# Decay attention in which each pair's scores are computed twice, each time into a single pair of PSUM banks, and the filler matmuls are left out

**Profile.** How to read it: one execution, slowest core, us unless ns; L and a number is a source line. 1 busy time by engine, 2 the same in 40 slices (tenths; PEclk the granted TensorE clock), 3 DMA queues, 4 the chain that set the end, 5 groups by cost and what they waited for, 6 DMA issues and landing times. The chain is left out here.

```text
span 3262.4 us, 59842 instructions
## 1 busy us (share of the span) xinstructions
PE 2755.1 (84%) x21608; PEld 1922.6 (59%) x21812; DVE 1960.3 (60%) x3888; ACT 1513.3 (46%) x2961; POOL 1262.8 (39%) x1551
## 2 busy tenths in 40 slices
PE   7999599995699999999999487887887788778476
PEld 6988477774355555555555365655555565555365
DVE  4598377775544445444444467667767766676634
ACT  1243166664232233323332257656666666666442
POOL 5363144443100000000000257656656665665371
PEclk9999599997799999999999659778768777787587
DMA  1010000000000000000000000000000000000002
GB/s 42 24 41 20 7 2 2 2 2 25 1 1 0 0 0 0 0 0 0 0 0 0 22 1 1 1 1 1 1 1 2 1 1 1 1 2 1 4 1 52
DMA packets 31576, 21.60 MB, mean 7 GB/s; under 512 B 24553, under 2 KB 28649, under 8 KB 31364
## 3 DMA queue, kind: packets, MB, share of 16 engines
q0 software_dynamic: 6144, 9.84, 1.3%
q1 hardware_dynamic: 25220, 8.94, 1.2%
HBM read 14.58 MB, written 4.19 MB: 6 GB/s over the span
## 5 line engine op out<-in xcount | busy, mean ns | idle before, releaser
L1245 DVE TENSOR_TENSOR prod<-c_h,act 128x512 f32<-128x512 f32 x352 | 243.4, 692 | 480.9 <-PE c_h L1097 396.8
L1177 ACT ACTIVATE act<-c_h 128x512 f32<-128x512 f32 x352 | 210.1, 597 | 655.9 <-PE c_h L1097 655.9
L1428 POOL TENSOR_TENSOR d_decay<-d_later,d_posg 128x768 f32<-128x768 f32 x128 | 232.7, 1818 | 425.6 <-DVE d_later L1827 425.6
L1124 PE MATMUL c_out<-e_w,hid 128*128 128x64 f32 x2816 | 388.8, 281 | 0.1
L1124 PEld LDWEIGHTS c_out<-e_w,hid 128*128 128x128 f32 x2816 | 340.6, 191 | 79.5 <-issue 79.3
L1071 POOL TENSOR_TENSOR x_rest<-flatT,x_hm 64x512 f32<-64x512 bf16 (+1 forms) x33 | 38.2, 1158 | 748.7 <-ACT x_hm L1157 724.7
L1469 PE MATMUL d_T<-ident,d_p 128*128 128x128 f32 x768 | 164.7, 335 | 189.5 <-ACT d_pT L1603 107.3
L1827 DVE TENSOR_TENSOR_SCAN d_later<-d_cont,d_ex 128x768 f32<-128x768 f32 x128 | 225.1, 1759 | 75.1 <-ACT d_ex L1621 75.1
L1097 PE MATMUL c_h<-x_hm,e_w_mm 128*128 128x512 bf16 x688 | 261.5, 380 | 3.8 <-ACT wT L1170 1.3
L1469 PEld LDWEIGHTS d_T<-ident,d_p 128*128 128x128 f32 x768 | 108.2, 169 | 256.8 <-issue 244.2
L1097 PE MATMUL c_h<-x_hl,e_w_lh 128*128 128x512 bf16 x658 | 249.9, 380 | 0.8
(11 more groups left out here) (356 smaller groups left out, 6323.6 us busy)
## 6 DMA issues: line engine op xcount, KB each, us to landing
out_h<-g_Y SPq DMA_DIRECT2D x8, 512.0 KB, 4.0
rows<-in_table,idx POOLq DMA_INDIRECT x128
e_w<-in_e_w SPq DMA_DIRECT2D x2, 704.0 KB
d_cont<-in_d_cont SPq DMA_DIRECT2D x1, 384.0 KB
e_w<-in_e_w SPq DMA_DIRECT2D x1, 352.0 KB
d_conv<-in_d_conv SPq DMA_DIRECT2D x1, 320.0 KB
d_wqk<-in_d_wqk SPq DMA_DIRECT2D x1, 256.0 KB
d_pos<-in_d_pos SPq DMA_DIRECT2D x1, 192.0 KB
```

Source lines behind the costliest of these rows:

```text
L1124: last = nc.tensor.matmul(bo[:, b * D:(b + 1) * D], hid[u][:, b * P:(b + 1) * P], w2[:, c, :], start=(c == 0 and b == 0), stop=(c == NCH - ...
L1177: nc.scalar.activation(act1[u][:], b1[u][:], ACT.Silu).then_inc(S["activated"], 1)
L1245: nc.vector.tensor_tensor(prod[u][:], b3[u][:], act1[u][:], ALU.mult).then_inc(S["multiplied"], 1)
L1428: pool.tensor_tensor(decay[u][:], later[u][:, 0:2 * SEG].rearrange("p (e s) -> p e s", e=2), posg[:, h:h + 2, :], ALU.mult).then_inc(U["pl ...
```

**Timings so far.**

| | before |
|---|---|
| median of 3 runs | 3248.08 us (3241.88 to 3271.4) |
| the profiled execution's own time | 3264.18 us |
| its span | 3262.4 us |
| granted TensorE clock, mean | 0.858 |
| PE busy | 2755.1 us (84%) |
| DVE busy | 1960.3 us (60%) |
| ACT busy | 1513.3 us (46%) |
| POOL busy | 1262.8 us (39%) |

**Reference program.**

```python
hid = _layernorm(low + sqrt_beta ** 2 * high + x, ln_w, ln_b)   # low: causal convolution of x, 5 taps
q, k, v = (proj(q_w, q_b), proj(k_w, k_b), proj(v_w, v_b))      # 8 heads of 8 values
scores = jnp.einsum('bhqd,bhkd->bhqk', q, k) / jnp.sqrt(jnp.float32(dk))
mask = jnp.tril(jnp.ones((s, s), bool))
p_ = jax.nn.softmax(jnp.where(mask, scores, -1e+32), axis=-1) * mask
distcum = jnp.cumsum(p_, axis=-1)
disttotal = p_.sum(-1, keepdims=True)
dist = jnp.sqrt(jnp.clip((disttotal - distcum) * pos, 0.0))     # pos: |i - j|
gamma = -jax.nn.softplus(gammas)[None]
total_effect = jnp.clip(jnp.exp(dist * gamma), 1e-05, 100000.0)
scores = jnp.where(mask, scores * total_effect, -1e+32)
p = jax.nn.softmax(scores, axis=-1)
p = p.at[:, :, 0, :].set(0.0)
out = jnp.einsum('bhqk,bhkd->bhqd', p, v)
out = out.transpose(0, 2, 1, 3).reshape(b, s, d)
return out @ out_w.T + out_b
```

**Patch.** The two alternating pairs of score banks become one pair `bS` for the first use and one pair `bR` for the second. The same matmuls are issued twice a step: the scores of step K+1 into `bS`, once step K has been shifted to SBUF, and those of step K-1 again into `bR`, once step K-2 has been weighed. The filler matmuls are left out. The transposed attention goes back into bank `bO`, not `bT`. Queries and keys are kept in three buffers, not two. VectorE multiplies decay and scores of step K-2 ahead of the scan of step K, where it multiplied those of step K-1 behind it; GpSimd and ScalarE take their parts of a step in another order.

```diff
-    KEEP_V, KEEP_P, KEEP_T = 3, 3, 8
-    WARM = 4
...
-        bS = [m_.ps(f"d_S{u}", [P, 2, 512]) for u in range(2)]
+        bS, bR = [m_.ps(f"d_{name}", [P, 2, 512]) for name in ("S", "R")]
...
                     if step_there(K - 1):
                         u = (K - 1) % 2
+                        h = 2 * ((K - 1) % PAIRS)
+                        pool.wait_ge(U["scanned"], K)
+                        if K - 1 >= 2:
+                            pool.wait_ge(U["weighed"], K - 2)
+                        pool.tensor_tensor(decay[u][:], later[u][:, 0:2 * SEG].rearrange("p (e s) -> p e s", e=2),
+                                           posg[:, h:h + 2, :], ALU.mult).then_inc(U["placed"], 1)
                         pool.wait_ge(U["inv_total"], 2 * K)
                         pool.wait_ge(U["placed"], K)
                         pool.tensor_tensor(long(decay[u]), long(decay[u]), wide(rtot[u], 1, P), ALU.mult)
                         pool.tensor_tensor(short(decay[u]), short(decay[u]), wide(rtot[u], 0, HALF), ALU.mult)\
                             .then_inc(U["scaled"], 1)
-                    if step_there(K - 2):
-                        u, w = (K - 2) % 2, (K - 2) % KEEP_P
-                        pool.wait_ge(U["max2_made"], 2 * (K - 1))
-                        pool.tensor_tensor(long(p2[w]), long(p2[w]), wide(mx2[u], 1, P), ALU.subtract)
-                        pool.tensor_tensor(short(p2[w]), short(p2[w]), wide(mx2[u], 0, HALF), ALU.subtract)\
-                            .then_inc(U["shifted2"], 1)
...
+                    if step_there(K - 2):
+                        u, w = K % 2, (K - 2) % KEEP_P
+                        pool.wait_ge(U["max2_made"], 2 * (K - 1))
+                        pool.tensor_tensor(long(p2[w]), long(p2[w]), wide(mx2[u], 1, P), ALU.subtract)
+                        pool.tensor_tensor(short(p2[w]), short(p2[w]), wide(mx2[u], 0, HALF), ALU.subtract)\
+                            .then_inc(U["shifted2"], 1)
...
-                def scores(K):
+                def scores(K, bank, made):
                     m, j = K // PAIRS, K % PAIRS
-                    u, s, c = K % 2, m % 2, j // 2
-                    if j == 0:
-                        pe.wait_ge(G["q_kept"], 2 * (m + 1))
-                        pe.wait_ge(G["k_kept"], m + 1)
-                    if K >= 2:
-                        pe.wait_ge(U["weighed"], K - 1)
+                    s, c = m % KEEP_Q, j // 2
                     for e in range(2):
-                        nc.tensor.matmul(bS[u][:, e, 0:SEG], ident_b[:], hide[:], start=True, stop=False)
+                        nc.tensor.matmul(bank[:, e, 0:SEG], ident_b[:], hide[:], start=True, stop=False)
                     for g, S in ((0, 1), (1, 1), (0, 0), (1, 0)):
                         cols = slice(g * P, (g + 1) * P) if S else slice(2 * P + g * HALF, 2 * P + (g + 1) * HALF)
                         keys = slice(g * P + (0 if S else HALF), (g + 1) * P)
                         for e in range(2):
                             r = slice(STRIP * (j % 2 * 2 + e), STRIP * (j % 2 * 2 + e) + 2 * HD)
-                            last = nc.tensor.matmul(bS[u][:, e, cols],
+                            last = nc.tensor.matmul(bank[:, e, cols],
                                                     qT[s][r, c, (2 * g + S) * P:(2 * g + S + 1) * P],
                                                     kT[s][r, c, keys], start=False, stop=(g == 1 and S == 0))
-                    last.then_inc(U["scored"], 1)
+                    last.then_inc(U[made], 1)
...
-                    if step_there(K):
-                        scores(K)
-                        if quad_there((K - 6) // 2):
-                            pe.wait_ge(Q["attT_kept"], (K - 6) // 2 + 1)
-                        for _ in range(WARM):
-                            nc.tensor.matmul(bO[:], ident_b[:], fill[:], start=True, stop=True)
                     if step_there(K - 3):
                         turn(K - 3, 0)
...
+                    if step_there(K + 1):
+                        if (K + 1) % PAIRS == 0:
+                            pe.wait_ge(G["q_kept"], 2 * ((K + 1) // PAIRS + 1))
+                            pe.wait_ge(G["k_kept"], (K + 1) // PAIRS + 1)
+                        if K >= 0:
+                            pe.wait_ge(U["shifted"], 2 * (K + 1))
+                        scores(K + 1, bS, "scored")
                     if K % 2 and quad_there(i):
                         values(i)
                     if step_there(K - 3):
                         turn(K - 3, 1)
+                    if step_there(K - 1):
+                        if K - 1 >= 1:
+                            pe.wait_ge(U["weighed"], K - 1)
+                        scores(K - 1, bR, "rescored")
...
-                        if step_there(K - 3):
-                            pe.wait_ge(U["pT_kept"], 2 * (K - 2))
-                        if i >= 1:
-                            pe.wait_ge(Q["y_made"], i)
                         for b in range(GB):
                             cols = slice(b * P, (b + 1) * P)
-                            last = nc.tensor.transpose(bT[:, cols], attT[:, cols], ident[:])
+                            last = nc.tensor.transpose(bO[:, cols], attT[:, cols], ident[:])
                         last.then_inc(Q["back"], 1)
...
+                    if step_there(K - 3):
+                        keep_turned(K - 3, 0)
+                    if step_there(K):
+                        act.wait_ge(U["shifted"], 2 * (K + 1))
+                        nc.scalar.activation(ex[K % 2][:], ex[K % 2][:], ACT.Exp).then_inc(U["exped"], 1)
                     if step_there(K - 1):
                         u = (K - 1) % 2
                         act.wait_ge(U["scaled"], K)
                         nc.scalar.activation(decay[u][:], decay[u][:], ACT.Ln, bias=1e-18).then_inc(U["log_done"], 1)
                         act.wait_ge(U["log_done"], K)
                         nc.scalar.activation(decay[u][:], decay[u][:], ACT.Exp, scale=0.5).then_inc(U["root_done"], 1)
-                    if step_there(K):
-                        act.wait_ge(U["shifted"], 2 * (K + 1))
-                        nc.scalar.activation(ex[K % 2][:], ex[K % 2][:], ACT.Exp).then_inc(U["exped"], 1)
-                    if step_there(K - 1):
-                        u = (K - 1) % 2
-                        act.wait_ge(U["root_done"], K)
-                        nc.scalar.activation(decay[u][:], decay[u][:], ACT.Exp, scale=-1.0).then_inc(U["decay_made"], 1)
-                    if step_there(K - 3):
-                        keep_turned(K - 3, 0)
-                    if step_there(K - 2):
-                        w = (K - 2) % KEEP_P
-                        act.wait_ge(U["shifted2"], K - 1)
-                        nc.scalar.activation(p2[w][:], p2[w][:], ACT.Exp).then_inc(U["exped2"], 1)
                     if j == 0:
                         n = m + 1
                         if there(n):
                             act.wait_ge(G["q_made"], n + 1)
-                            if n >= 2:
-                                act.wait_ge(U["scored"], PAIRS * (n - 1))
+                            if n >= KEEP_Q:
+                                act.wait_ge(U["rescored"], PAIRS * (n - KEEP_Q + 1))
                             for side in range(2):
-                                out = grouped(qT[n % 2][:].rearrange("p c x -> p (c x)"), P)
+                                out = grouped(qT[n % KEEP_Q][:].rearrange("p c x -> p (c x)"), P)
...
+                    if step_there(K - 1):
+                        u = (K - 1) % 2
+                        act.wait_ge(U["root_done"], K)
+                        nc.scalar.activation(decay[u][:], decay[u][:], ACT.Exp, scale=-1.0).then_inc(U["decay_made"], 1)
...
+                    if step_there(K - 2):
+                        w = (K - 2) % KEEP_P
+                        act.wait_ge(U["shifted2"], K - 1)
+                        nc.scalar.activation(p2[w][:], p2[w][:], ACT.Exp).then_inc(U["exped2"], 1)
...
                     if step_there(K):
                         u = K % 2
                         dve.wait_ge(U["scored"], K + 1)
-                        if K >= 2:
-                            dve.wait_ge(U["exped"], K - 1)
-                        nc.vector.tensor_reduce(mx[u][:, 1], long(bS[u]), AX, ALU.max).then_inc(U["max_made"], 1)
-                        nc.vector.tensor_reduce(mx[u][:, 0], short(bS[u]), AX, ALU.max).then_inc(U["max_made"], 1)
+                        nc.vector.tensor_reduce(mx[u][:, 1], long(bS), AX, ALU.max).then_inc(U["max_made"], 1)
+                        nc.vector.tensor_reduce(mx[u][:, 0], short(bS), AX, ALU.max).then_inc(U["max_made"], 1)
                         dve.wait_ge(U["max_made"], 2 * K + 1)
                         if K >= 2:
                             dve.wait_ge(U["scanned"], K - 1)
```

(65 more changed lines are left out.)

**After the run.** The kernel now needs 4.2% more time.

The changed kernel takes 3374.72 us (median of 10 runs) where the kernel before takes 3254.83 us (10 runs beside it). The ratio is 1.0417, with a 95% interval of 1.0349 to 1.0485: slower, and outside the range that was given.

The account below looks back on a forecast made before the run. It took VectorE's wait for scores, held up by a bank pair, as the bound, then TensorE. At 8.4 us a step, 0.93 us less times 128 steps is 120 us: 3248 - 120 = 3128; predicted 3125 us, range 3040 to 3225.

Parts of the forecast that it names:

- VectorE's wait for the scores is removed: Fourth stage, VectorE: first scores would be ready when VectorE comes to them, ending a wait of 127.2 us in 75 steps.
- That is worth up to 1.7 us a step: VectorE in the fourth stage: ending its wait for scores saves up to 1.7 us a step; its own work is 6.4 us.
- The fillers' removal gives TensorE 1.05 us a step back: TensorE in the fourth stage: leaving out the filler matmuls frees at least 1.05 us a step (78.8/75).
- TensorE's busy time is about 8.5 us a step at the old clock, less where fewer gaps let it rise: TensorE, fourth stage: busy time goes from 7.6 to about 8.5 us a step at clock 0.76 and 0.74, or less.
- the 2.0 us in the sum: TensorE, fourth stage: predicted cost of making the scores a second time, 1.36 + 0.64 = 2.0 us a step.
- TensorE becomes the bound: Fourth stage: TensorE would bound the step, unevenly, with convolution (3.3 us) and query projection added in each group's first step.
- The way to the slower side: no fillers, a clock under 0.75, 9.7 us of TensorE a step, 3295 us: TensorE, fourth stage: without fillers the clock drops, doubled scores run at the slow level, ending near 3295 us; chance of slower 0.08.

**Why the prediction was wrong.**

The main cause of the loss is the removal of the filler matmuls, and through it the granted clock of TensorE. In the new order, four fillers of 128 rows put back in each step, in front of the first transposes, took the kernel from 3375 to 3045 us and the stage's clock from 0.62 to 0.99. The same four with 16 rows filled TensorE's time as well (98% busy) and left the clock at 0.67 and the time at 3396 us (profiled execution; median 3435). In the old order, taking the fillers out and nothing else took it from 3247 to 3348 us and the clock from 0.78 to 0.63. Compared at like clock, the rest of the change is small: near the full level the old order takes 3089 us (eight fillers, clock 0.98) and the new one 3045 us (four fillers, 0.99); without fillers they take 3348 and 3375 us, and the intervals of their ratios to the kernel before overlap (1.025 to 1.040 and 1.035 to 1.049).

Point by point:

- *VectorE's wait for the scores is removed.* Right: between 2300 and 3000 us it fell from 127.2 us in 75 steps to 8.9 us in 67. But VectorE then waited for TensorE elsewhere, 113.4 us for the output projection and 80.3 us for the transposed attention, which it had not done before.
- *That is worth up to 1.7 us a step.* At most a quarter of it came. At near full clock the old order lasts 600/74 = 8.11 us a step (eight fillers) and the new one 600/78 = 7.69 us (four), so the whole reordering, with its doubled scores and fewer fillers, is worth 0.42 us. Half of the 1.7 us went with the clock: with eight fillers the old order's wait is 0.86 us. And the new order gives time back on GpSimd, which is busy 558.96 of 600 us there, 7.2 us a step, against 378.27/64 = 5.9 us in the kernel before.
- *The fillers' removal gives TensorE 1.05 us a step back.* This is the step that failed, in its sign. The fillers were priced as work alone. They carried the clock: without them the other matmuls took longer, a transpose 394 ns for 328, and the removal alone cost 101 us in the old order.
- *TensorE's busy time is about 8.5 us a step at the old clock, less where fewer gaps let it rise.* It was 551.99/56 = 9.9 us; the second scores took 2.35 us for the 2.0 us in the sum, and the rest of the excess is the other matmuls at the lower clock. The gaps did shrink, from 19% of the stage to 8%, and the clock fell all the same. The belief that fewer gaps can only raise the clock was the error behind it. With the gap filled by 16-row matmuls TensorE was 98% busy at a clock of 0.67; with 15% idle, but the second scoring made of 128-row matmuls, it had 0.97. The doubled scores are sixteen matmuls of 16 rows, like the fillers that did not hold the clock; that these f32 matmuls act on it in the same way is argued from that, with one sign for it: leaving them out raised the clock from 0.62 to 0.70.
- *TensorE becomes the bound.* Right, at 92% busy; with the clock restored it shares that with GpSimd (96% and 93%).
- *The way to the slower side: no fillers, a clock under 0.75, 9.7 us of TensorE a step, 3295 us.* That is what happened, with 9.9 us for 9.7. It was given a chance of 0.08. Its time was 80 us too low, as it took TensorE's busy time for the whole step, which lasted 10.5 us (1331.2 us for 127 steps from the first scan to the last). Nothing in the rows of before had tied the clock to gaps, and the kernel before carried four matmuls a step whose only effect could be on TensorE itself; that should have weighed for this way.

The doubled scoring has a price too: without fillers, leaving its sixteen matmuls out gave 3181 us, 194 us less than with them and less than the kernel before. So in the new order the loss needed both, the missing fillers and the doubled scores; putting the fillers back is worth more (330 us against 194), and with them the same doubled work stands inside 3045 us. How much of the 194 us is work and how much is clock (0.70 against 0.62) no run separates: a kernel with fillers and without the sixteen matmuls was not tried.

The Trainium skill, "TensorE: Matmul & The Clock Gate", section "What's actually happening", has the slow level as the default, left when TensorE has lately been busy. The two levels show here (1.11 and 1.97 us for the same matmuls). The traces agree with the levels, but busy time alone does not decide here: 98% busy with 16-row fillers had 0.67, 85% busy with 128-row matmuls in place of the second scores had 0.97, and the changed kernel had 0.50 over 12.5 us in which TensorE was busy throughout. There the measurement decides.

Open is what exactly the clock responds to: these runs separate 16 rows from 128 at equal count, type and columns, and no more than that.

**What to carry to other kernels.**

Before taking out matmuls whose results are unused, or adding many of few rows, read the granted clock of that stage; here a low clock in a stage where TensorE was nearly always busy came from the kind of its matmuls, not from its gaps. Price such fillers by a run with none and one with twice as many: here 0, 4 and 8 a step gave 3348, 3247 and 3089 us. And judge a reordering at equal clock, as otherwise the clock's change hides what the order is worth (here 0.42 us a step).

**What the runs showed of the hardware that was not expected.**

A TensorE that is busy 98% of a stage can still be granted only 0.67 of its clock. With four matmuls a step of 128 rows in place of 16 and all else the same it was busy 96% and had 0.99.

GpSimd and VectorE slow each other in the new order. The subtraction of the second maximum on GpSimd (128x512) took a mean of 1039 ns before and 2044 ns in the changed order with fillers, and VectorE's scan 1758 and 2052 ns. The timeline of the changed kernel without fillers shows the subtraction beside the scan and alone:

```profile
2604.37 1.75 DVE L1828 TENSOR_TENSOR_SCAN d_later<-d_cont,d_ex 128x768 f32<-128x768 f32 x1
...
2604.53 2.42 POOL L1424 TENSOR_TENSOR d_p<-d_p,d_mx 128x512 f32<-128x512 f32 x1 [3.38 <-DVE d_mx L1822]
...
2633.62 1.04 POOL L1424 TENSOR_TENSOR d_p<-d_p,d_mx 128x512 f32<-128x512 f32 x1 [2.26 <-DVE d_mx L1822]
...
2635.46 1.76 DVE L1828 TENSOR_TENSOR_SCAN d_later<-d_cont,d_ex 128x768 f32<-128x768 f32 x1 [1.91 <-ACT d_ex L1608]
```

Under the scan the subtraction takes 2.42 us, alone 1.04 us. In these cases the one that starts second is held up: at 2526.96 us the same subtraction starts 0.04 us ahead of the scan and takes 1.04 us, and the scan takes 2.62 us in place of 1.76. The new order puts the subtraction right behind the second maximum, where the scan follows on VectorE. The Trainium skill, "GPSIMD Engine Reference", section "Key points", says that GpSimd shares its SBUF interfaces with VectorE and contends with instructions that read two SBUF inputs, as the scan does; the trace agrees, with those times. What it costs the whole kernel was not tried.
